# Attention side work joined at seven places a stage, and a mixture-of-experts tail that sums odd experts before plain transposes

## The chip, the cores and the metric

One core of one Trainium2 chip. The metric is the device time of a run in microseconds (us); lower is better.

## The reference

The input is 16 batches of 256 tokens with 64 channels, FP32. A depthwise convolution of five taps with stride 2 gives 128 tokens, which are normalised per channel over batch and time and passed through a PReLU. Then h = h + attention(layernorm(h)), then h = h + experts(layernorm(h)).

```
q, vf, vb = x @ wqv.T + bqv            # 8 heads of 64 each
k = x[:, :, None, :] * wk
a[s, t] = -sum_w |q[s, w] - k[t, w]| / sqrt(64)      # a zero row is appended ahead of the softmax
a = softmax over s;  o = sum over heads of (a @ vf + a^T @ vb)
attention = x + (o * sigmoid(1.702 * o)) @ fan.T + b
experts: six MLPs of three layers 64x64; softmax router of two layers; the two best experts, weighted
```

## The kernel before

The kernel is written by hand: each engine has its own instruction stream in program order, and semaphores tie them together.

**Attention** runs in eight stages S (NG = 8), each for a pair of batches (BG = 2). The L1 distance has no matmul form, so it is written as a sum of relus: for 16 sets k of 4 tokens, ScalarE and VectorE write `relu(q - x)` for all heads into one of three slots of `D` (`relu_piece`, L371 and L372, eight pieces of 128x1024 a set), and PE reduces each set over the channels with 32 matmuls on 32-column parts of the array (`distances`, L1215, 64 records a set). `act_pieces` says which of the eight pieces are ScalarE's: three, or four in some sets. A slot is free again when PE has done the set three before (`set_free`).

While the distances of stage S accumulate in four PSUM banks, the side work of stage S-1 and S+1 passes through the other four, between PE's sets. By the number k of the set that it follows, in the loop over k:

- exponentials and row sums by ScalarE (`exps`, L432) after its pieces 1, 3, 5, 7; VectorE divides (`normalise`, L802 to L806) after its pieces 2, 4, 6, 8;
- PE transposes a quarter of A (`transpose_a`, four transposes, L1243) after sets 2, 4, 6, 8; ScalarE copies it out (`save_at`, L438) after its pieces 5, 7, 9, 11;
- PE multiplies a quarter by V (`mix`, eight matmuls on 64-column halves, L1255) after sets 5, 7, 9, 11;
- query projections of the next stage (`project_q`, L1185) after 8 and 10, `linear_rows` (L1198) after 11, V projections (`project_v`, L1193) after 12 and 13, `linear_part` (L1205) after 15;
- in some stages a layer norm's transposes (`transpose_x`), `project_y`, `transpose_x2` or `router_second` after 6, and `weigh_x` after 11.

VectorE also moves queries and V out of PSUM (`save_q`, `save_v`) and carries convolution statistics, `affine`, `prelu`, layer norms, residuals and the router's arithmetic in its stream, each put after one set's pieces.

**The tail** begins when the last sets are reduced (`last_distances`). It finishes attention for stage 7, then runs 12 units u = (chunk c, expert pair m): `first_layer` (L1311), relu, `second_layer` (L1325), two relus by ScalarE (L501), a product with the router weights by VectorE (`weigh`, L924) that PE has spread over the partitions (`spread_weights`, L1340), and `third_layer` (L1361), which adds the three pairs of a chunk up in PSUM. An odd expert's result has the two batches in exchanged halves, because the 64x64 parts of the array are used crosswise. So `save_y` copies even and odd results apart (L509, and L929 for the last), and `transpose_y` (L1375) brings both back by matmuls, with the identity for the even and a constant `swap` for the odd, adding them in PSUM. `finish` adds the residual and the SP queue stores.

PE's order in iteration u was:

```
first_layer(u+4); second_layer(u+2); third_layer(u-1); spread_weights(u); router work; transpose_y
```

Of the kernel before, what the change touches and what calls it, by code (L numbers as in the profile page):

```python
# [7 lines left out]
ALU = mybir.AluOpType  # L8
# [8 lines left out]
BG = 2  # L17
# [24 lines left out]
for _k, _names in enumerate(([("conv_w", TAPS), ("conv_c", 1), ("gamma_c", 1), ("beta_c", 1), ("alpha_c", 1), ("wk", NH), ("bq", NH),  # L42
# [3 lines left out]
                ("w1", NE // 2 * P), ("w2", NE // 2 * C), ("w3", NE * C), ("pick", NE * P), ("swap", P)])):  # L46
# [30 lines left out]
def build(nc, x_t, cols, cols2, rows, out):  # L77
    with ExitStack() as ctx:
# [86 lines left out]
        yT = D_flat[2][:, 12 * n_unit + NB * C:14 * n_unit + NB * C].rearrange("p (k j n) -> p k j n", k=2, j=2)  # L165
# [100 lines left out]
        y_saved, back_psum = sem("y_saved"), sem("back_psum")  # L266
# [108 lines left out]
        def _(act):  # L375
# [152 lines left out]
            for S in range(NG):  # L528
                for k in range(SETS):
# [59 lines left out]
            for u in range(len(UNITS)):  # L589
# [6 lines left out]
                if u == 1:  # L596
                    save_x2t(2)
                if u == 2:
                    router_hidden(2)
                if u == 4:  # L600
                    router_exp(2, 1)
                    save_cwt(1)
                if u == 5:
                    router_exp(2, 2)
                if u == 8:
                    save_cwt(2)
                if u in (3, 6, 9):
                    save_y(u // 3 - 1)
            save_y(3)

        @block.vector
        def _(dve):
# [362 lines left out]
            for S in range(NG):  # L975
                for k in range(SETS):
                    pieces(S, k)
                    if S == 0:
# [669 lines left out]
```

## Time and profile before

| | before |
|---|---|
| runs | 630.94, 631.0, 633.91 us; median 631.0 |
| profiled execution | 631.03 us, its span 629.1 us |
| PE busy | 618.5 us (98%) |
| VectorE busy | 556.0 us (88%) |
| ScalarE busy | 536.4 us (85%) |
| distances, L1215 | 455.0 us on PE, 8064 records |
| granted TensorE clock | 1.000 over the span |
| chain that ended last | PE 89%, VectorE 8%, DMA 2% |

A timeline row is a stretch of instructions of one line, merged: start, length, engine, line, operation, output and inputs with their shapes, count, and in brackets the idle time ahead and what ended it. A matmul of FP32 leaves two records, a transpose one. Lengths of neighbouring PE rows overlap a little, because matmuls are pipelined; the difference of two starts is what a stretch takes.

### The profile page before, as it was taken

The page shows a single profiled execution, that of the slowest core. Times are in us where ns is not written, and L with a number is a line of the kernel's source. Part 1 is how long each engine was busy: PE and PEld are TensorE (multiplying, and loading weights), DVE is VectorE, ACT ScalarE, POOL GpSimd, SP SyncE. Part 2 cuts the span into 40 slices and gives each one's busy share as a digit, 9 for nine tenths or more (in the row PEclk, how much of TensorE's full clock was granted, in tenths as well). Part 3 has the DMA queues.
Part 4 walks back from the last instruction along what each step waited for, and adds up shares of the span by engine and source line. Part 5 has one row for each costly group of instructions (what it writes and reads, how often), then busy time and mean ns, then how long its engine had stood idle before and what let it go on. Part 6 is the DMA issues. An engine that isn't in the chain of part 4 may idle for free.

```text
span 629.1 us, 21769 instructions
## 1 busy us (share of the span) xinstructions
PE 618.5 (98%) x9757; PEld 365.1 (58%) x9757; DVE 556.0 (88%) x1073; ACT 536.4 (85%) x805; POOL 19.9 (3%) x26
## 2 busy tenths in 40 slices
PE   7999999999999999999999999999999999999997
PEld 7655655655556555655556555665566555664553
DVE  6989899999997799989997899998997799889653
ACT  3999969987999689977999689968999599986672
POOL 2010001000100000000100000001000000001000
PEclk9999999999999999999999999999999999999999
DMA  6000000000000000000000000000000000000001
GB/s 229 3 3 2 2 3 2 2 2 3 2 3 1 2 3 3 3 2 3 2 3 2 2 3 2 2 2 3 2 2 2 2 3 3 2 2 3 1 2 34
DMA packets 3644, 5.50 MB, mean 9 GB/s; under 512 B 2400, under 2 KB 2912, under 8 KB 3424
## 3 DMA queue, kind: packets, MB, share of 16 engines
q1 hardware_dynamic: 2832, 2.72, 1.4%
q8 instruction: 76, 1.25, 0.8%
q10 hardware_dynamic: 720, 1.41, 0.7%
q14 instruction: 16, 0.13, 0.1%
HBM read 3.60 MB, written 0.52 MB: 7 GB/s over the span
## 4 chain that ended last, share of the span: by engine, by line
PE 89%; DVE 8%; DMA 2%; issue 1%; ACT 0%; ACTq 0%; POOL 0%; DVEq 0%
PE ps L1215 65%; PE ps L1255 5%; DVE D L372 5%; PE ps L1243 3%; PE ps L1185 3%; PE ps L1193 3%; DMA const<-cols 2%; PE ps L1235 1%; PE ps L1205 1%; PE ps L1361 1%; PE ps L1311 1%; PE ps L1325 1%; PE ps L1375 1%; PE ps L1198 1%; PE ps L1176 1%
## 5 line engine op out<-in xcount | busy, mean ns | idle before, releaser
L1215 PE MATMUL ps<-D,hot 128*32 128x256 f32 x8064 | 455.0, 380 | 1.4 <-DVE D L372 1.0
L1215 PEld LDWEIGHTS ps<-D,hot 128*32 128x32 f32 x8064 | 252.2, 110 | 187.0 <-issue 23.7
L371 ACT ACTIVATE D<-qn,neg_x 128x1024 f32<-128x1024 f32 x211 | 224.0, 1145 | 10.8 <-PE ps L1215 10.5
L371 ACT ACTIVATE D<-xc,neg_x 128x1024 f32<-128x1024 f32 x202 | 215.4, 1152 | 16.6 <-PE ps L1215 16.4
L372 DVE TENSOR_SCALAR D<-xc,neg_x 128x1024 f32<-128x1024 f32 x310 | 209.7, 750 | 1.8 <-PE ps L1215 1.2
L372 DVE TENSOR_SCALAR D<-qn,neg_x 128x1024 f32<-128x1024 f32 x301 | 203.4, 750 | 2.0 <-PE ps L1215 1.6
L432 ACT ACTIVATE A<-ps,neg_xw 128x128 f32<-128x128 f32 x128 | 44.9, 366 | 6.7 <-PE ps L1235 5.4
L821 DVE TENSOR_TENSOR V<-ps,row 128x512 f32<-128x512 f32 x32 | 20.6, 686 | 9.3 <-PE ps L1193 9.2
L432 ACT ACTIVATION_READ_ACCUMULATOR A<-ps,neg_xw 128x1 f32 x128 | 26.6, 208 | 0.0
L1255 PE MATMUL ps<-AT,V 128*64 128x128 f32 x256 | 26.4, 285 | 0.0
L780 DVE TENSOR_SCALAR xc<-ps,const,inv_wk 128x256 f32<-128x256 f32 x32 | 15.2, 538 | 11.9 <-PE ps L1185 6.0
L1255 PE MATMUL ps<-A,V 128*64 128x128 f32 x256 | 24.9, 273 | 0.0
L444 ACT ACTIVATE lin_row<-ps 128x256 f32<-128x256 f32 x8 | 3.1, 383 | 23.9 <-PE ps L1198 23.9
L806 DVE TENSOR_TENSOR A<-A,rden 128x512 f32<-128x512 f32 x32 | 22.1, 692 | 1.1
L1255 PEld LDWEIGHTS ps<-AT,V 128*64 128x64 f32 x256 | 14.5, 136 | 12.5 <-issue 12.1
L1243 PE MATMUL ps<-const,A 128*128 128x128 f32 x128 | 21.0, 286 | 0.0
L1243 PEld LDWEIGHTS ps<-const,A 128*128 128x128 f32 x128 | 13.4, 140 | 12.9 <-issue 12.5
L438 ACT ACTIVATE AT<-ps 128x512 f32<-128x512 f32 x32 | 19.4, 605 | 0.4 <-PE ps L1243 0.3
L319 POOL TENSOR_TENSOR small<-small,minus_half 128x8 f32<-128x8 f32 (+2 forms) x5 | 9.5, 1896 | 317.7 <-DVE small L748 287.5
L1185 PE MATMUL ps<-XT,const 64*128 64x256 f32 x128 | 18.3, 402 | 0.1
L1193 PE MATMUL ps<-const,XT 64*128 64x512 f32 x64 | 18.1, 641 | 0.0
L924 DVE TENSOR_TENSOR D<-D,ps 128x512 f32<-128x512 f32 x12 | 8.1, 685 | 9.6 <-PE ps L1340 9.1
(182 smaller groups left out, 332.4 us busy)
## 6 DMA issues: line engine op xcount, KB each, us to landing
const<-cols SPq DMA_DIRECT2D x1, 1099.0 KB, 11.3
const<-cols ACTq DMA_DIRECT2D x1, 640.0 KB, 9.8
xc<-x_t SPq DMA_DIRECT2D x1, 520.0 KB, 7.8
row<-rows ACTq DMA_DIRECT2D x1, 512.0 KB, 11.6
out<-D SPq DMA_DIRECT2D x4, 128.0 KB, 2.0
xc<-x_t SPq DMA_DIRECT2D x2, 130.0 KB, 2.6
xc<-x_t SPq DMA_DIRECT2D x1, 260.0 KB, 5.7
row<-rows ACTq DMA_DIRECT2D x1, 149.0 KB, 5.9
```

Source lines behind the costliest of these rows:

```text
L371: return nc.scalar.activation(dst, qn[S % 2][:, :, b, :], ACT.Relu, bias=minus_x)
L372: return nc.vector.tensor_scalar(dst, qn[S % 2][:, :, b, :], minus_x, 0.0, ALU.add, ALU.max)
L432: e = nc.scalar.activation(A[:, hd, b, :], R(G)[:, hd, b * T:(b + 1) * T], ACT.Exp, scale=-0.25, bias=neg_xw[:, at, hd:hd + 1], accum_out= ...
L438: nc.scalar.activation(AT[:, 2 * j:2 * j + 2, :, :], ps[:, side(G + 1, j), :].rearrange("p (h b t) -> p h b t", h=2, b=BG), ACT.Copy).then ...
L780: ins = nc.vector.tensor_scalar(qn[G % 2][:, hd, :, :], ps[:, bank + half, k * GC:(k + 1) * GC].rearrange("p (b t) -> p b t", b=BG), cst(" ...
L806: nc.vector.tensor_tensor(A[:, hs, :, :], A[:, hs, :, :], rden[:, hs, :].unsqueeze(3).to_broadcast([P, 2, BG, T]), ALU.mult).then_inc(a_re ...
L821: ins = nc.vector.tensor_tensor(V[:, b, half, :], ps[:, bank[half], :], rw("bv")[:, 512 * half:512 * half + 512], ALU.add)
L1185: ins = nc.tensor.matmul(ps[:, bank + half, k * GC:(k + 1) * GC], wq[rows, 2 * turn + k, :], XT[rows, BG * G:BG * G + BG, :], start=(k == ...
L1193: ins = nc.tensor.matmul(ps[:, bank[half], :], XT[rows, BG * G + b, :], wv[rows, :], start=True, stop=True, skip_group_check=True)
L1215: ins = nc.tensor.matmul(R(S)[32 * g:32 * g + 32, hd, :], hot[:, hd, at:at + 32], D[:, n % SLOTS, g, hd * GC:(hd + 1) * GC], start=False, ...
L1243: ins = nc.tensor.transpose(ps[:, side(G + 1, j), n * T:(n + 1) * T], A[:, 2 * j + n // 2, n % 2, :], ident)
L1255: ins = nc.tensor.matmul(ps[C * b:C * b + C, side(G + 1), 0:T], V[:, b, d, hd * C:(hd + 1) * C], (AT, A)[d][:, hd, b, :], start=(hd == 0 a ...
```

## The change

Attention: transposes 0 and 1 of a stage follow set 4, transpose 2, mixes 0 and 1 and the occasional side work follow set 7, transpose 3 and the first query projection set 8, the second set 10, mixes 2 and 3 and the linear rows set 11, and both V projections set 13; ScalarE's third and fourth copies come after its pieces 8 and 10, and its share of pieces is dealt out anew. In stage 6 the linear rows stay after set 12, in stage 7 the first V projection does. Three steps of a layer norm (`affine(2, ...)`) move from stage 1 to stage 0.

Tail: the router weights of the odd experts are spread exchanged (`pick` holds `i ^ e % 2`), so that the third layer exchanges back and leaves both results of a chunk in the same halves. ScalarE copies the odd one (`save_odd_y`), VectorE adds it to the even one (`sum_y`), and two plain transposes replace four matmuls; the constant `swap` goes. `third_layer(u)` and `spread_weights(u+1)` are issued an iteration sooner; the router's steps for the last batches, the copies of the weights and `weigh(1)` to `weigh(7)` shift in their streams. `transpose_x2(1)` and its copy go behind the last distances and exponentials.

The core of the diff:

```diff
-        yT = D_flat[2][:, 12 * n_unit + NB * C:14 * n_unit + NB * C].rearrange("p (k j n) -> p k j n", k=2, j=2)
+        yT = D_flat[2][:, 12 * n_unit + NB * C:13 * n_unit + NB * C].rearrange("p (k n) -> p k n", k=2)
+        y_odd = D_flat[2][:, 13 * n_unit + NB * C:13 * n_unit + NB * C + BG * T]
...
         def act_pieces(S, k):
-            four = k in (1, 2, 4, 5, 7, 8, 10, 11, 13, 14) if S == 0 else k in ((14,) if S == 1 else (4, 9, 14))
-            return ((0, 1), (1, 1), (2, 1), (3, 1)) if four else ((0, 1), (2, 1), (3, 1))
+            if S > 1 and k == 6:
+                return ((0, 1), (2, 1))
+            four = {0: (1, 2, 4, 5, 7, 8, 10, 11, 13, 14), 1: (12, 14), 5: (0, 9, 10, 12, 14), 7: (0, 9, 10, 11, 12, 13)}
+            if k in four.get(S, (0, 9, 12, 14)):
+                return ((0, 1), (1, 1), (2, 1), (3, 1))
+            return ((0, 1), (2, 1), (3, 1))
...
-            def save_y(c):
+            def save_odd_y(c):
+
                 act.wait_ge(y_psum, NE // 2 * (c + 1))
-                if c > 1:
-                    act.wait_ge(back_psum, c - 1)
-                for j in range(2 if c + 1 < len(CHUNKS) else 1):
-                    nc.scalar.activation(yT[:, c % 2, j, :], y_psum_of(c)[:, j, :], ACT.Copy).then_inc(y_saved, 1)
+                act.wait_ge(y_saved, c)
+                nc.scalar.activation(y_odd, y_psum_of(c)[:, 1, :], ACT.Copy).then_inc(odd_saved, 1)
...
-                        if k in (5, 7, 9, 11):
-                            save_at(S - 1, k // 2 - 2)
+                        if k in (5, 7, 8, 10):
+                            save_at(S - 1, (5, 7, 8, 10).index(k))
...
             first_relu(0)
-            save_x2t(1)
             exps(NG - 1, 2)
             save_at(NG - 1, 0)
             exps(NG - 1, 3)
+            save_x2t(1)
...
-                if u == 1:
+                if u == 2:
                     save_x2t(2)
-                if u == 2:
+                if u == 3:
                     router_hidden(2)
                 if u == 4:
                     router_exp(2, 1)
+                if u == 5:
                     save_cwt(1)
-                if u == 5:
                     router_exp(2, 2)
-                if u == 8:
+                if u == 7:
                     save_cwt(2)
-                if u in (3, 6, 9):
-                    save_y(u // 3 - 1)
-            save_y(3)
+                if u % 3 == 2:
+                    save_odd_y(u // 3)
...
-            def save_last_y():
-                dve.wait_ge(y_psum, NE // 2 * len(CHUNKS))
-                nc.vector.tensor_copy(yT[:, 1, 1, :], y_psum_of(len(CHUNKS) - 1)[:, 1, :]).then_inc(y_saved, 1)
+            def sum_y(c):
+
+                dve.wait_ge(odd_saved, c + 1)
+                if c > 1:
+                    dve.wait_ge(back_psum, c - 1)
+                y = y_psum_of(c)
+                nc.vector.tensor_tensor(yT[:, c % 2, :], y[:, 0, :], y_odd, ALU.add).then_inc(y_saved, 1)
...
+                        if k == 12:
+                            affine(2, 0)
                         if k == 14:
                             conv_variance(2)
+                            affine(2, 1)
+                            affine(2, 2)
...
-                        if k == 14:
+                        if k == (14 if S + 1 == NG else 15):
                             save_v(S, 1, (side(S, 1), side(S, 2)), 0)
...
+                        for j in {4: (0, 1), 7: (2,)}.get(k, ()):
+                            transpose_a(S - 1, j)
+                        for j in {7: (0, 1), 11: (2, 3)}.get(k, ()):
+                            mix(S - 1, j)
+                        if k == 7:
+                            pe.wait_ge(e_ready, 4 * S)
+                            if S in (1, 2, 4):
+                                transpose_x(S // 2 + 2)
+                            if S == 5:
+                                project_y(0)
+                            if S == 6:
+                                transpose_x2(0)
+                            if S == 7:
+                                router_second(0)
+                        if k == 8:
+                            if S in (1, 2, 4):
+                                pe.wait_ge(neg_x_ready[S // 2 + 2], 2)
+                            if S == 5:
+                                pe.wait_ge(h_ready[0], 1)
+                            if S == 6:
+                                pe.wait_ge(x2t_ready[0], 1)
+                            if S == 7:
+                                pe.wait_ge(logit_read[0], 1)
+                            transpose_a(S - 1, 3)
...
-                            if k == 12:
+                            if k == 13:
                                 pe.wait_ge(q_ready, 2 * (S + 1) + 4)
                                 project_v(S, 1, (side(S, 1), side(S, 2)))
...
                     if c:
-                        pe.wait_ge(y_saved, 2 * c)
+                        pe.wait_ge(y_saved, c)
...
                     for i in range(BG):
-                        rows = slice(C * i, C * i + C)
-                        to = C * (i ^ j)
+                        at = C * (i ^ j)
+                        rows = slice(at, at + C)
...
-                pe.wait_ge(y_saved, 2 * c + 2)
-                for j in range(2):
-                    for g in range(2):
-                        ins = nc.tensor.matmul(ps[:, BACK_BANK, g * P:(g + 1) * P], yT[:, c % 2, j, g * T:(g + 1) * T],
-                                               cst("swap") if j else ident, start=(j == 0 and g == 0), stop=(j == 1),
-                                               skip_group_check=True)
+                pe.wait_ge(y_saved, c + 1)
+                for g in range(2):
+                    ins = nc.tensor.transpose(ps[:, BACK_BANK, g * P:(g + 1) * P], yT[:, c % 2, g * T:(g + 1) * T], ident)
...
             pe.wait_ge(v_ready, 2 * NG)
-            transpose_x2(1)
             first_layer(0)
             last_distances(2)
             transpose_a(NG - 1, 0)
             last_distances(3)
+            transpose_x2(1)
             transpose_a(NG - 1, 1)
...
-            for u in range(len(UNITS) + 1):
+            for u in range(len(UNITS)):
+                if u == 2:
+                    transpose_x2(2)
+                if u == 3:
+                    router_first(2)
+                if u == 4:
+                    router_second(2)
+                if u == 5:
+                    pe.wait_ge(logit_read[2], 1)
+                    transpose_cw(1)
+                if u == 7:
+                    pe.wait_ge(result_ready, 1)
+                    transpose_cw(2)
                 if u + 4 < len(UNITS):
                     first_layer(u + 4)
                 if u + 2 < len(UNITS):
                     second_layer(u + 2)
...
                 if u in (6, 9, 11):
                     transpose_y(u // 3 - 2 if u < 11 else 2)
+                third_layer(u)
+                if u + 1 < len(UNITS) - 2:
+                    spread_weights(u + 1)
+                if u == len(UNITS) - 4:
+                    spread_weights(u + 2)
+                    spread_weights(u + 3)
             transpose_y(3)
...
-    put("swap", slice(0, P), np.roll(np.eye(P, dtype=dt), C, axis=1))
...
-                put_block("pick", slice(one, one + 1), e, i, np.ones((1, C), dt))
+                put_block("pick", slice(one, one + 1), e, i ^ e % 2, np.ones((1, C), dt))
```

VectorE's stream in the tail, new order: `norm_centre`, **`weigh(1)`**, `last_variance(2)`, `router_weights(1)`, `second_scale(2)`, `router_parts(1)`, `weigh(2)`, `weigh(3)`, **`sum_y(0)`**, `router_in(2)`, `weigh(4)`, `router_probabilities(2)`, `router_ranks(2, 0)`, `weigh(5)`, `router_ranks(2, 1)`, `router_weights(2)`, `weigh(6)`, **`sum_y(1)`**, `finish(0)`, `router_parts(2)`, `weigh(7)`, `weigh(8)`, `weigh(9)`, **`sum_y(2)`**, `weigh(10)`, `finish(1)`, `weigh(11)`, `finish(2)`, **`sum_y(3)`**, `finish(3)`.

## Rows read from the trace of the kernel before

**Rows 1.** PE's timeline, stage 3: start us, length us, engine, line, operation, count.

```profile
232.32 10.57 PE L1215 MATMUL ps<-D,hot 128*32 128x256 f32 x192
242.82 0.66 PE L1243 MATMUL ps<-const,A 128*128 128x128 f32 x4
243.41 7.11 PE L1215 MATMUL ps<-D,hot 128*32 128x256 f32 x128
...
251.04 3.66 PE L1215 MATMUL ps<-D,hot 128*32 128x256 f32 x64
254.63 0.44 PE L1255 MATMUL ps<-AT,V 128*64 128x128 f32 x4
...
255.65 3.66 PE L1215 MATMUL ps<-D,hot 128*32 128x256 f32 x64
...
301.63 2.58 PE L1215 MATMUL ps<-D,hot 128*32 128x256 f32 x44
```

**Rows 2.** PE's timeline, stage 2, from the third transposition piece to set 7.

```profile
188.28 0.66 PE L1243 MATMUL ps<-const,A 128*128 128x128 f32 x4
...
189.30 3.66 PE L1215 MATMUL ps<-D,hot 128*32 128x256 f32 x64
```

**Rows 3.** PE's timeline, tail: the last two mix pieces and what follows.

```profile
590.56 0.44 PE L1255 MATMUL ps<-AT,V 128*64 128x128 f32 x4
...
592.46 0.39 PE L1340 MATMUL ps<-cwT_b,pick_b 36*128 36x256 bf16 x2
```

**Rows 4.** VectorE's timeline, stage 5: pieces 5 and 6, a normalise step, pieces 7.

```profile
387.05 6.72 DVE L372 TENSOR_SCALAR D<-xc,neg_x 128x1024 f32<-128x1024 f32 x10
393.68 0.17 DVE L802 TENSOR_SCALAR den<-den 128x4 f32<-128x4 f32 x1
...
394.71 6.71 DVE L372 TENSOR_SCALAR D<-xc,neg_x 128x1024 f32<-128x1024 f32 x10
```

**Rows 5.** PE's timeline, stage 5, set 5.

```profile
391.31 3.66 PE L1215 MATMUL ps<-D,hot 128*32 128x256 f32 x64
```

**Rows 6.** ScalarE's timeline, stage 3: the first of four exponentials, then pieces.

```profile
247.83 0.36 ACT L432 ACTIVATE A<-ps,neg_xw 128x128 f32<-128x128 f32 x1
...
249.68 6.36 ACT L371 ACTIVATE D<-xc,neg_x 128x1024 f32<-128x1024 f32 x6
```

**Rows 7.** VectorE's timeline, the end of stage 0 and the start of stage 1.

```profile
71.57 0.26 DVE L761 COPY neg_xw<-ps 128x16 f32<-128x16 f32 x2 [1.11 <-PE ps L1178]
...
81.33 1.90 DVE L780 TENSOR_SCALAR xc<-ps,const,inv_wk 128x256 f32<-128x256 f32 x4 [0.84 <-PE ps L1185]
...
86.58 0.98 DVE L698 TENSOR_SCALAR tmp<-h,small 128x64 f32<-128x64 f32 x4
...
88.52 3.40 DVE L372 TENSOR_SCALAR D<-xc,neg_x 128x1024 f32<-128x1024 f32 x5
```

**Rows 8.** PE's timeline, stage 1, set 4.

```profile
106.01 3.66 PE L1215 MATMUL ps<-D,hot 128*32 128x256 f32 x64 [0.68 <-DVE D L372]
```

**Rows 9.** PE's timeline, tail: transposes of x2 and of y.

```profile
599.83 0.44 PE L1274 MATMUL ps<-const,tmp 128*128 128x128 f32 x2
600.19 0.66 PE L1311 MATMUL ps<-XT,const 64*64 64x256 f32 x8
...
611.47 1.16 PE L1375 MATMUL ps<-const,D 128*128 128x128 f32 x8
612.56 0.66 PE L1311 MATMUL ps<-XT,const 64*64 64x256 f32 x8
...
625.12 1.13 PE L1375 MATMUL ps<-const,D 128*128 128x128 f32 x8 [0.64 <-DVE D L929]
```

**Rows 10.** ScalarE's timeline, tail: the copies of the weights and two relus.

```profile
607.80 0.38 ACT L477 ACTIVATE cwT_b<-ps 36x256 bf16<-36x256 f32 x1 [0.87 <-PE ps L1297]
...
608.42 0.69 ACT L494 ACTIVATE D<-ps,const 128x512 f32<-128x512 f32 x1
609.01 0.83 ACT L501 ACTIVATE D<-ps,const 128x256 f32<-128x256 f32 x2
```

More of the change, by code:

```diff
@@ L45 @@
                [("fan", P), ("rw1", BG * RH), ("rw2", BG * NE), ("rb1", 1), ("b1", NE // 2), ("b2", NE), ("b3", P),
-                ("w1", NE // 2 * P), ("w2", NE // 2 * C), ("w3", NE * C), ("pick", NE * P), ("swap", P)])):
+                ("w1", NE // 2 * P), ("w2", NE // 2 * C), ("w3", NE * C), ("pick", NE * P)])):
     _at = 0
@@ L1030, in _ @@
                         if k == 0:
-                            affine(2, 0)
-                            affine(2, 1)
-                            affine(2, 2)
-                        if k == 1:
                             prelu(2, 0)
                             prelu(2, 1)
+                        if k == 1:
                             norm_stats(2)
@@ L1105, in _ @@
             norm_centre(LATE[2], late_centred[2])
+            weigh(1)
             last_variance(2)
@@ L1109, in _ @@
             router_parts(1)
-            weigh(1)
             weigh(2)
             weigh(3)
+            sum_y(0)
             router_in(2)
@@ L1118, in _ @@
             router_ranks(2, 1)
+            router_weights(2)
             weigh(6)
-            router_weights(2)
-            weigh(7)
+            sum_y(1)
             finish(0)
             router_parts(2)
+            weigh(7)
             weigh(8)
             weigh(9)
+            sum_y(2)
             weigh(10)
@@ L1129, in _ @@
             finish(2)
-            save_last_y()
+            sum_y(3)
             finish(3)
@@ L1322, in second_layer @@
                     pe.wait_ge(h2_ready, 2 * u)
-                for j, i in ((0, 0), (1, 1), (0, 1), (1, 0)):
-                    rows = slice(C * j, C * j + C)
-                    ins = nc.tensor.matmul(ps[C * i:C * i + C, 2 + j, 0:BG * T], cst("w2")[rows, m * C:(m + 1) * C],
-                                           H1[rows, u, i, :], start=True, stop=True, skip_group_check=True,
-                                           tile_position=(C * j, C * i))
+                for i in range(BG):
+                    for j in range(2):
+                        rows = slice(C * j, C * j + C)
+                        to = C * (i ^ j)
+                        ins = nc.tensor.matmul(ps[to:to + C, 2 + j, 0:BG * T], cst("w2")[rows, m * C:(m + 1) * C],
+                                               H1[rows, u, i, :], start=True, stop=True, skip_group_check=True,
+                                               tile_position=(C * j, to))
                 ins.then_inc(h2_psum, 1)
@@ L1357, in third_layer @@
                     for i in range(BG):
-                        rows = slice(C * i, C * i + C)
-                        to = C * (i ^ j)
+                        at = C * (i ^ j)
+                        rows = slice(at, at + C)
                         e = 2 * m + j
-                        ins = nc.tensor.matmul(y[to:to + C, j, :], cst("w3")[rows, e * C:(e + 1) * C], H2c[rows, u, j, :],
+                        ins = nc.tensor.matmul(y[C * i:C * i + C, j, :], cst("w3")[rows, e * C:(e + 1) * C], H2c[rows, u, j, :],
                                                start=(m == 0 and j == 1), stop=(m == NE // 2 - 1), skip_group_check=True,
-                                               tile_position=(C * i, to))
+                                               tile_position=(at, C * i))
                 ins.then_inc(y_psum, 1)
@@ L1446, in _ @@
                     else:
-                        if k in (2, 4, 6, 8):
-                            transpose_a(S - 1, k // 2 - 1)
-                        if k in (5, 7, 9, 11):
-                            mix(S - 1, (k - 5) // 2)
+                        for j in {4: (0, 1), 7: (2,)}.get(k, ()):
[22 more added lines that the diff above has]
+                            transpose_a(S - 1, 3)
                         if S + 1 < NG:
@@ L1550, in _ @@
                     second_layer(u + 2)
-                if u:
-                    third_layer(u - 1)
-                if 0 < u < len(UNITS) - 2:
-                    spread_weights(u)
-                if u == len(UNITS) - 3:
-                    spread_weights(u + 1)
-                    spread_weights(u + 2)
-                if u == 1:
-                    transpose_x2(2)
-                if u == 2:
-                    router_first(2)
-                if u == 3:
-                    router_second(2)
-                if u == 4:
-                    pe.wait_ge(logit_read[2], 1)
-                    transpose_cw(1)
-                if u == 8:
-                    pe.wait_ge(result_ready, 1)
-                    transpose_cw(2)
                 if u in (6, 9, 11):
                     transpose_y(u // 3 - 2 if u < 11 else 2)
+                third_layer(u)
[4 more added lines that the diff above has]
+                    spread_weights(u + 3)
             transpose_y(3)
```

24 lines of the change are left out of this document (1 added, 23 removed).

## The prediction

> **What bounds the kernel now.** The profiled execution took 631.03 us, of which its span is 629.1; the median of the runs is 631.0, so the sum is made against 631.03 and needs no correction. I read PE's timeline first. In a stage without side work PE goes from one set of distances to the next without a gap: three sets take 10.57 us and two 7.11, so a further set costs 3.46 [rows 1]. The stage lasts 69.31 us (232.32 to 301.63), of which 16 sets are 55.4; the other 13.9 us are transposes, mixes and projections, cut in at twelve places (after sets 2, 4 to 13 and 15), on the same engine. The next thing to see is what a cut costs by itself. A set with other work behind it lasts 3.59 (251.04 to 254.63) in place of 3.46, so 0.13 go to leaving the distances. A transposition piece alone takes 0.59 (242.82 to 243.41), a mix piece alone 1.02 (254.63 to 255.65) [rows 1]. Joined with its like each is cheaper: two groups of four transposes take 1.02 together (188.28 to 189.30) [rows 2], and two mix pieces 1.90 (590.56 to 592.46) [rows 3].
>
> Then I read the two engines that make the pieces, because a PE that runs sooner asks for them sooner. A piece costs VectorE 0.67 (6.72 for ten) and a normalise step 1.03 (393.68 to 394.71). At its tightest, set 5 of stage 5, VectorE ends the pieces at about 390.4 (387.05 plus five of 0.67) and PE takes them up at 391.31: 0.9 us to spare [rows 4, 5]. A piece costs ScalarE 1.06 (6.36 for six); four exponentials and a saved transpose take 1.85 together (247.83 to 249.68) [rows 6], of which I give the transpose 0.5.
>
> **Attention, part by part.** The new order cuts after sets 4, 7, 8, 10, 11, 13 and 15: five cuts fewer in stages 1 to 5, four fewer in stage 6 (its linear rows keep a cut of their own after set 12) and in stage 7 (which has neither query projection nor linear part, and keeps its first V projection after set 12).
> - Leaving the distances: 5 x 0.13 = 0.65, or 0.52 in stages 6 and 7.
> - Transposes 0 and 1 together: 2 x 0.59 - 1.02 = 0.16.
> - Mixes 0 and 1, and 2 and 3: twice (2 x 1.02 - 1.90) = 0.28.
> - The two V projections joined (not in stage 7): no row shows such a pair. It saves between nothing and 0.2 beyond the cut; I take 0.14, from the mix pair, the nearest row. The Trainium skill ("TensorEngine Tiling (Array Packing)", Key Properties) says that changing the tiling mode drains the engine and changing the tile does not; two V projections are one mode, so by that rule the value would be nearer the upper end.
> - The side work that stood joined to transpose 2 (layer-norm transposes, projection, router) now stands behind a mix: 0.59 for the transpose in place of 0.49, so 0.10 back in all stages but 3.
> This makes 1.23 in stage 3, 1.13 in 1, 2, 4 and 5, 1.00 in 6 and 0.86 in 7: 7.6 us. The work itself stays the same.
>
> **What the feeders do.** I walk one stage with these prices, from its set 0 at 0. PE ends set 4 at 17.4, the two transposes at 18.4, and begins sets 6, 7 and 8 at 21.9, 25.3 and 31.4. ScalarE ends its pieces for set 5 and the third group of exponentials at 15.8, and its queue then stands at the first saved transpose until 18.0; it ends pieces 6 (two now, so that this fits) at 20.7, pieces 7 at 23.9, pieces 8 at 29.0. Each is 1.2 to 2.4 ahead. The copies at sets 8 and 10 find their transposes done within 0.6 us of being reached, and what is queued behind them, pieces 9 and 11, is 2.3 and 3.4 ahead of PE. VectorE has one piece less at set 0 and one more at sets 4 and 6. In stages 3, 6 and 7 it stays over 1 us ahead. In stages 2 and 4 the layer norm's steps bring it to within 0.1 at set 7: I take 0.1 lost in each. In stage 5 two residuals and the gating stand in the same stretch, and the walk gives pieces 7 at 25.6 against 25.3: 0.3 lost. Set 11 of that stage has 0.4 left; projection 0 now ends at 32.6, and the residual, the mean and the centring follow it.
>
> In stage 1 three affine steps (1.94, from 86.58 to 88.52) stand on VectorE's queue between its pieces 0 and 1, and PE later waits 0.68 for pieces at 106.01 [rows 7, 8]. They move to stage 0, where VectorE idles 1.11 after its pieces 13 and 0.84 after its pieces 15 [rows 7], and so cost nothing; were that cover gone they would cost 1.9 there, as they do now. ScalarE is late next: its pieces 4 and 6 come 0.2 to 0.4 after PE wants them. I credit 0.7 for the wait that goes and count this as its bound; the small waits at sets 3, 5 and 7 replace each other. Attention in all: 7.6 + 0.7 - 0.5 = 7.8 us.
>
> **The tail.** Four transposing matmul groups of eight records become plain transposes: 1.09 (611.47 to 612.56) against 0.36 for two (599.83 to 600.19) [rows 9]. Three of them, 2.2 us, lie on PE's path. The Trainium skill ("TensorE: Matmul & The Clock Gate", Terms) has transposes of FP32 four times as fast as matmuls; by that two would take 0.14 and the three save 2.9, but rows go before it. The last one's wait grows: before, both halves are copied side by side and PE starts at 625.12, 0.64 after it ran out of work [rows 9]. Now ScalarE's copy and VectorE's sum follow each other, 0.5 more, and PE takes 0.7 less: 0.2 gained.
>
> Against that stand new waits. The spread of unit 6 is now issued at the end of iteration 5 and needs the router weights' copies, which ScalarE makes after both relus of that iteration: from the end of first_layer(9) 0.59 for the first relu (608.42 to 609.01), 0.7 for the second (0.83 busy, the last of which overlaps) and 0.62 for the copies (607.80 to 608.42), 1.9 in all [rows 10], while PE has second_layer and third_layer, 1.0: PE waits 0.9 to 1.0. VectorE's second variance now stands behind weigh(1), so transpose_x2(2) is 0.4 late. Third layers that begin one iteration sooner fill 0.5 of today's idle time ahead of units 1 and 2; the later bank waits take 0.2. Net +1.1. Moving transpose_x2(1) and its copy behind the last exponentials saves 0.1. Tail: 2.2 + 0.2 + 0.1 - 1.1 = 1.4 us, with -1 to +3 as its ends. The constants lose the 128 swapping columns, on a load that nothing waits for; the reordered second and third layers issue the same matmuls to the same parts of the array: both at nothing.
>
> **The sum.** 631.03 - 7.8 - 1.4 = 621.8 us, 1.5% less. 0.5%, or 3.2 us, is about what a measurement of this kernel can tell from no change.
>
> **The rivals.**
> 1. *The feeders become the bound* at sets 7 and 11, by some 0.5 us in each of seven stages. For it: VectorE's spare time above is 0.1 to 0.3 in three stages, and my walk leaves out every handover. Against: four stages show over 1 us. 621.8 + 3.5 = 625.3.
> 2. *Only the exit from the distances is saved.* If a joined piece costs in attention what one costs alone (the mix pair's row comes from the tail, where other shapes stand around it), 7.6 becomes 4.3 less the 0.6 given back, so 3.7: 625.7. Against: the pair of transposes is a row of a stage.
> 3. *The tail loses.* The relus, the weights' copies and the y copies all pass ScalarE's queue; if each of three chunks waits once, the tail's end of -1 holds: 624.2.
> 4. *Slower: ScalarE stands at its first saved transpose.* It cannot make pieces 6 while it waits, in every one of seven stages. It decides once ScalarE reaches sets 6 or 7 over 1.2 us late against the walk; each microsecond beyond costs a microsecond per stage, so that 1.8 beyond gives 631 - 9.2 + 12.6 = 634.4. For it: a queue in order, and the copy is reached 2.2 us before it can run. Against: that 3 us is nearly three pieces, and the two-piece step at set 6 pays back one.
> 5. *Nothing gained*, each cut's cost reappearing as waits on VectorE: 630.
>
> **How the numbers follow.** 0.64 for the forecast (its own range is 619 to 624, from the V pair, the waits in stages 1, 2, 4 and 5, and a tail that gains 0 to 3), 0.16 for rival 1, 0.06 for rival 2, 0.08 for rival 3, 0.03 for rival 4, 0.03 for rival 5. From the forecast's lower end to past rivals 1 to 3 the range is 618.8 to 626.5. Faster by over 0.5% takes the forecast and rivals 1 to 3, 0.94; within it, rival 5, 0.03; slower, rival 4, 0.03.
>
> **What would show it.** In stage 3 of the new profile: seven cuts, 68.1 us from set 0 to set 0, mix pairs at 1.9, transposes 0 and 1 at 1.0, V pair near 2.0. PE's waits for VectorE's pieces: stage 1 under 0.8, stage 5 near 0.3, the others nearly nothing. Two transposes of y at 0.36, and a wait of near 1 us ahead of the spread of unit 6. I am wrong if PE waits for ScalarE's or VectorE's pieces by more than 0.3 in most stages, or if the tail does not shrink.

## The result, and the profile after

The changed kernel takes 627.35 us (median of 20 runs, 624.27 to 631.59) against 632.77 us for before in the same rounds (630.77 to 633.99). The ratio is 0.9917, with a 95% interval of 0.9902 to 0.9933: faster by 0.8%, where 1.5% was forecast. The median lies above the stated range, which ended at 626.5. The profiled execution took 624.74 us (span 622.7), 6.3 us less than before's 631.03, and 2.6 us under the median of its own runs. Two questions follow: why the profile shows 6.3 us and not 9.2, and why the runs show only 5.4.

The first is answered stage by stage. This is the view by stretches of the changed kernel's profile, each stretch a stage from its set 0 to the next (the last one the tail up to the last finish). The columns are length, then PE, PE's weight loads, VectorE, ScalarE and GpSimd, each with its busy time and its instructions, then the granted clock, the DMA share and GB/s.

```profile
90.19:159.34 69.15, 68.83 (x1155) 41.71 (x1151) 67.15 (x129) 65.50 (x98) 3.40 (x2) 1.00 0.01 2
159.34:229.84 70.50, 70.00 (x1165) 43.13 (x1161) 63.70 (x114) 63.13 (x92) 1.94 (x1) 1.00 0.01 2
229.84:297.80 67.96, 67.96 (x1151) 40.80 (x1147) 63.92 (x114) 61.46 (x89) 0.00 (x0) 1.00 0.01 2
297.80:368.29 70.49, 70.00 (x1165) 43.12 (x1161) 65.27 (x120) 63.66 (x93) 1.94 (x1) 1.00 0.01 2
368.29:438.14 69.85, 69.26 (x1159) 41.64 (x1155) 66.11 (x114) 63.02 (x91) 2.61 (x1) 1.00 0.01 2
438.14:509.05 70.91, 70.91 (x1166) 42.49 (x1163) 62.18 (x106) 63.03 (x92) 0.00 (x0) 1.00 0.01 2
509.05:567.76 58.71, 58.71 (x1000) 35.71 (x996) 53.36 (x99) 55.58 (x82) 1.94 (x1) 1.00 0.01 2
567.76:620.28 52.52, 46.39 (x566) 23.83 (x564) 32.28 (x102) 29.89 (x90) 1.01 (x1) 1.00 0.04 9
```

| us | before | forecast | after | with one thing changed |
|---|---|---|---|---|
| stage 1 | 71.27 | 69.4 | 69.15 | 71.10 with the affine steps back |
| stage 2 | 70.96 | 69.9 | 70.50 | 69.77 with the norm's transposes ahead |
| stage 3 | 69.31 | 68.1 | 67.96 | |
| stage 4 | 70.96 | 69.9 | 70.49 | 69.77, the same |
| stage 5 | 70.20 | 69.4 | 69.85 | 69.05 with the residuals moved |
| stage 6 | 71.96 | 71.0 | 70.91 | |
| stage 7 | 59.72 | 58.9 | 58.71 | |
| tail | 52.24 | 50.8 | 52.52 | 50.45 with the old order |

A stage repeats from one profile of the changed kernel to another within 0.02 us, so these differences are real. Stages 1, 3, 6 and 7 came out as forecast or a little better, stages 2, 4 and 5 gave back half a microsecond each, and the tail, which was to take 1.4 less, took 0.28 more. In stage 3 PE's timeline shows the joins:

```profile
229.84 17.47 PE L1227 MATMUL ps<-D,hot 128*32 128x256 f32 x320
247.24 1.09 PE L1255 MATMUL ps<-const,A 128*128 128x128 f32 x8
248.26 10.57 PE L1227 MATMUL ps<-D,hot 128*32 128x256 f32 x192
258.76 0.66 PE L1255 MATMUL ps<-const,A 128*128 128x128 f32 x4
...
261.25 3.66 PE L1227 MATMUL ps<-D,hot 128*32 128x256 f32 x64
...
287.76 1.99 PE L1205 MATMUL ps<-const,XT 64*128 64x512 f32 x8
289.68 7.11 PE L1227 MATMUL ps<-D,hot 128*32 128x256 f32 x128
```

Sets 0 to 4 now run without a cut, the two transposition pieces take 1.02 (247.24 to 248.26) as in [rows 2], transpose 2 and two mixes 2.49 (258.76 to 261.25: 0.59 and 1.90, as in [rows 1, 3]), and the V pair 1.92 (287.76 to 289.68), 0.20 under two single ones at 1.06 each: the upper end of its bound.

In stage 2 PE waits after the first query projection, and ScalarE's timeline shows for what:

```profile
195.67 1.14 PE L1197 MATMUL ps<-XT,const 64*128 64x256 f32 x8
197.30 3.01 PE L1227 MATMUL ps<-D,hot 128*32 128x256 f32 x52 [0.50 <-ACT D L377]
```

```profile
189.11 0.60 ACT L444 ACTIVATE AT<-ps 128x512 f32<-128x512 f32 x1 [0.89 <-PE ps L1255]
191.60 0.60 ACT L398 ACTIVATE XT<-ps 128x512 f32<-128x512 f32 x1 [1.88 <-PE ps L1179]
192.09 0.77 ACT L403 ACTIVATE neg_x<-ps 64x256 f32<-64x256 f32 x2
192.89 7.39 ACT L377 ACTIVATE D<-qn,neg_x 128x1024 f32<-128x1024 f32 x7
```

ScalarE has its copy of transpose 2 done at 189.7 and then stands 1.88 us until PE has made the layer norm's transposes, which come behind both mixes. Copying them takes until 192.89, and only then do its four pieces for set 9 begin. PE gets them 0.50 late.

In stage 5 it is VectorE at set 7, as forecast, only more (0.59 right ahead of set 7; sets 5 and 6 take 7.70, from 386.72 to 394.42, where two undisturbed take 6.92, so 0.78 in all):

```profile
385.69 1.09 PE L1255 MATMUL ps<-const,A 128*128 128x128 f32 x8
386.72 7.11 PE L1227 MATMUL ps<-D,hot 128*32 128x256 f32 x128
394.42 3.66 PE L1227 MATMUL ps<-D,hot 128*32 128x256 f32 x64 [0.59 <-DVE D L378]
```

And the tail, where before PE waited 0.62, 0.36, 0.15, 0.28, 0.60 and 0.64, as these rows of the changed kernel:

```profile
589.25 0.66 PE L1339 MATMUL ps<-D,const 64*64 64x256 f32 x8 [0.62 <-ACT D L507]
...
594.58 0.44 PE L1286 MATMUL ps<-const,tmp 128*128 128x128 f32 x2 [1.17 <-DVE tmp L858]
...
596.34 0.66 PE L1375 MATMUL ps<-D,const 64*64 64x256 f32 x8 [0.30 <-DVE D L928]
...
602.46 0.66 PE L1375 MATMUL ps<-D,const 64*64 64x256 f32 x8 [0.28 <-DVE D L928]
...
605.79 0.66 PE L1375 MATMUL ps<-D,const 64*64 64x256 f32 x8 [1.00 <-DVE D L928]
...
607.84 0.44 PE L1388 MATMUL ps<-const,D 128*128 128x128 f32 x2
608.52 0.70 PE L1366 MATMUL ps<-xn2x,const 36*128 36x256 f32 x2 [0.24 <-DVE D L937]
...
617.33 0.44 PE L1388 MATMUL ps<-const,D 128*128 128x128 f32 x2
617.70 0.66 PE L1375 MATMUL ps<-D,const 64*64 64x256 f32 x8
619.41 0.41 PE L1388 MATMUL ps<-const,D 128*128 128x128 f32 x2 [1.05 <-DVE D L937]
```

What is to be seen: the waits behind "ACT D L507" for units 1 and 2 have shrunk to one of 0.62, as forecast, and two transposes of y take 0.37 (617.33 to 617.70), where 0.36 was taken from a row and not 0.14. But PE stands 1.17 ahead of transpose_x2(2) (594.58), 1.00 ahead of the third layer of unit 5 (605.79), and 1.05 ahead of the last transposes (0.64 before).

### The profile page after: what moved, and what is told of

Read it like the earlier page. It is cut to its first block, busy times and chain, and to the rows that moved or that the text cites. A ratio compares the mean times of both kernels' runs of the same rounds, so it can differ in the third digit from the quotient of the medians.

```text
span 622.7 us, 21734 instructions
## 1 busy us (share of the span) xinstructions
PE 608.2 (98%) x9733; PEld 368.2 (59%) x9733; DVE 553.7 (89%) x1072; ACT 539.1 (87%) x806; POOL 20.0 (3%) x26
## 4 chain that ended last, share of the span: by engine, by line
PE 76%; DVE 11%; ACT 6%; issue 5%; POOL 0%; ACTq 0%; POOLq 0%; DVEq 0%
PE ps L1227 59%; DVE D L378 7%; PE ps L1267 4%; ACT D L377 4%; PE ps L1197 2%; PE ps L1205 2%; PE ps L1255 2%; PE ps L1217 1%; PE ps L1210 1%; PE ps L1158 1%; PE ps L1188 1%; DVE V L825 1%; PE ps L1375 1%; ACT A L438 0%; POOL small L325 0%
## 5 line engine op out<-in xcount | busy, mean ns | idle before, releaser
L1227 PE MATMUL ps<-D,hot 128*32 128x256 f32 x8064 | 448.6, 380 | 2.3 <-ACT D L377 1.3
L1227 PEld LDWEIGHTS ps<-D,hot 128*32 128x32 f32 x8064 | 257.6, 110 | 183.4 <-issue 18.5
L377 ACT ACTIVATE D<-xc,neg_x 128x1024 f32<-128x1024 f32 x206 | 218.5, 1144 | 3.6 <-PE ps L1227 3.5
L378 DVE TENSOR_SCALAR D<-xc,neg_x 128x1024 f32<-128x1024 f32 x306 | 206.8, 747 | 0.8
L1267 PE MATMUL ps<-A,V 128*64 128x128 f32 x256 | 24.9, 273 | 0.0
L1255 PE MATMUL ps<-const,A 128*128 128x128 f32 x128 | 19.4, 282 | 0.0
L1205 PE MATMUL ps<-const,XT 64*128 64x512 f32 x64 | 16.4, 621 | 0.0
L1267 PEld LDWEIGHTS ps<-A,V 128*64 128x64 f32 x256 | 16.2, 137 | 0.0
L500 ACT ACTIVATE D<-ps,const 128x512 f32<-128x512 f32 x10 | 6.9, 688 | 10.4 <-PE ps L1323 10.4
```

The costliest lines, as they stand in the source:

```text
L377: return nc.scalar.activation(dst, qn[S % 2][:, :, b, :], ACT.Relu, bias=minus_x)
L378: return nc.vector.tensor_scalar(dst, qn[S % 2][:, :, b, :], minus_x, 0.0, ALU.add, ALU.max)
L1205: ins = nc.tensor.matmul(ps[:, bank[half], :], XT[rows, BG * G + b, :], wv[rows, :], start=True, stop=True, skip_group_check=True)
L1227: ins = nc.tensor.matmul(R(S)[32 * g:32 * g + 32, hd, :], hot[:, hd, at:at + 32], D[:, n % SLOTS, g, hd * GC:(hd + 1) * GC], start=False, ...
L1255: ins = nc.tensor.transpose(ps[:, side(G + 1, j), n * T:(n + 1) * T], A[:, 2 * j + n // 2, n % 2, :], ident)
L1267: ins = nc.tensor.matmul(ps[C * b:C * b + C, side(G + 1), 0:T], V[:, b, d, hd * C:(hd + 1) * C], (AT, A)[d][:, hd, b, :], start=(hd == 0 a ...
```

## The experiments

Each was run on a chip with the kernel before beside it; ratios are to it. Stage lengths come from each kernel's profile.

**The two halves apart.** Attention's part with the old tail, and the tail's part with the old attention; there is no shorter diff than the parts of the change themselves.

> The change's attention part alone, with the tail of before. Theory A (the joins pay as priced, and what is missing was lost in waits that the joined order brings: 0.5 us each in stages 2 and 4 where PE waits for ScalarE after set 8, 0.5 in stage 5 for VectorE, and 1.7 in the tail): stages 1 to 7 take 6.6 to 7.0 us less than before and the tail the same as before, so 6.5 to 7.0 us in all, 624.2. Theory B (the tail part gives its 1.4 us as predicted and attention gives less): 4.5 to 5.5 us, 626.

Measured: 625.28 us, ratio 0.9893 [0.9864, 0.9922]; stages 1 to 7 equal to the changed kernel's within 0.01, the tail 52.47. By profile 624.58, so 6.45 less than before. The stages give 6.5, just under theory A's 6.6, and the tail is not the same as before but 0.23 longer: the first stretch of the last distances takes 3.90 us (567.93 to 571.83) where it took 3.68 (574.47 to 578.15). Its cause was not isolated.

> The change's tail part alone, with the attention of before (and of before its dealing of pieces). Theory A: nothing gained, 631 give or take 0.5, since the cheaper transposes of y are given back in waits for transpose_x2(2) and the third layer. Theory B: 1.4 us gained, 629.6.

Measured: 632.83 us, ratio 1.0017 [0.9999, 1.0035], the tail 52.26. The tail's part is worth nothing at all; theory A holds here, and nearly for attention.

> The changed kernel once more on the chip of the others, as their reference. Both theories: a profile within 0.5 us of the first in every stage; 624.5 to 628 by run. If the granted clock of a run lies below 1.0, its span should be longer by the same share of the kernel, and the spread of the runs is the clock's (theory C); if runs with the clock at 1.0 spread as much, it is not.

Measured: 626.63 us, ratio 0.9912 [0.9878, 0.9947]; every stage within 0.02, but the tail 53.87, because the granted clock fell in it (below).

**The order in stages 2 and 4.**

```diff
+                        if k == 7 and S in (1, 2, 4):
+                            pe.wait_ge(e_ready, 4 * S)
+                            transpose_x(S // 2 + 2)
                         for j in {4: (0, 1), 7: (2,)}.get(k, ()):
...
-                            if S in (1, 2, 4):
-                                transpose_x(S // 2 + 2)
```

> The changed kernel with the layer norm's transposes of stages 1, 2 and 4 ahead of transpose 2 in the group behind set 7, in place of behind mix 1. Theory A: ScalarE copies them out 1.9 us sooner, PE's wait of 0.5 for pieces 9 goes, and transpose 2 is joined to its like (0.1): 0.6 to 0.7 us less in each of stages 2 and 4, up to 0.6 in stage 1, 1.3 to 1.9 in all. Rival (the wait is for pieces that ScalarE would bring late anyway): only 0.1 per stage, 0.3.

Measured: 623.75 us, ratio 0.9877 [0.9843, 0.9911]. Stages 2 and 4 take 69.77 each, 0.73 less, stage 1 69.01, 0.14 less: 1.6 in all. It was the order, not ScalarE's load.

**VectorE in stage 5.**

```diff
-                    if S == 5 and k in (2, 4):
+                    if S == 6 and k in (2, 4):
                         residual(k // 2 + 2)
```

> The changed kernel with the two residual additions of stage 5 (1.8 us of VectorE ahead of its pieces 3 and 5) moved to the same places of stage 6, where VectorE is over 1.4 us ahead. Theory A (VectorE is late at set 7 of stage 5 and PE waits 0.77 there): stage 5 takes 69.1 us in place of 69.85, stage 6 stays at 70.9. Rival (the wait comes from normalise or from ScalarE): stage 5 stays, or stage 6 grows by as much.

Measured: stage 5 69.05, 0.80 less, but stage 6 71.36, 0.45 more. Both theories have a part: the residuals' load makes the wait, and stage 6 had not the room that I gave it. (The old dealing, below, also takes 0.48 off stage 5, so the load came from the new dealing as well.) 627.16 us, ratio 0.9902 [0.9872, 0.9932], says little, since the clock fell here too.

**The tail.** First VectorE's order:

```diff
-            weigh(1)
             last_variance(2)
             router_weights(1)
+            weigh(1)
             second_scale(2)
```

> The changed kernel with the second variance and router_weights(1) ahead of weigh(1) on VectorE, where it idles 2.5 us for the spread of unit 1. Theory A (that idle time is why transpose_x2(2) is late and PE stands 1.17 us): the tail from the last distances to the last finish takes 51.4 us in place of 52.5. Rival (the wait is taken over by the third layer, which waits for weigh right behind): 52.0 to 52.5.

Measured: 623.25 us, ratio 0.9858 [0.9833, 0.9883], the tail 51.29: 1.23 less. The waits of 1.17 and 0.30 are gone, and one of 0.63, for ScalarE's copy, is new:

```profile
597.86 0.65 PE L1295 MATMUL ps<-XT,const 128*64 128x256 f32 x2 [0.63 <-ACT XT L465]
```

```diff
             router_probabilities(2)
-            router_ranks(2, 0)
             weigh(5)
+            router_ranks(2, 0)
             router_ranks(2, 1)
...
+                if u == 4:
+                    router_exp(2, 1)
                 if u + 2 < len(UNITS):
                     second_relu(u + 2)
```

> The same as the kernel before it, and weigh(5) ahead of router_ranks(2, 0), and the router's first exponential of unit 4 ahead of the second relus. Theory A (PE's wait of 1.00 us ahead of the third layer of unit 5 is VectorE's order too): a further 0.5 to 1.0 less, 50.5 to 50.9. Rival (the router's chain to the weights of the last batches is then the later one, and PE waits for it ahead of transpose_cw(2)): 51.2 to 51.5.

Measured: 623.66 us, ratio 0.9864 [0.9837, 0.9891], the tail 51.29 again. Neither theory: PE's wait for unit 5 is gone, and in its place, in this kernel's PE timeline, stands the one that the prediction had named, ahead of the spread of unit 6, for the copies of the weights:

```profile
605.46 0.38 PE L1354 MATMUL ps<-cwT_b,pick_b 36*128 36x256 bf16 x2 [1.29 <-ACT xn2x L484]
```

In the changed kernel it was hidden behind the wait for unit 5 (only 0.1 was left of it). Then the old order with the new way of y: ScalarE, VectorE and PE as before, with `save_odd_y` where `save_y` was, `sum_y` behind `weigh(3)`, `weigh(6)`, `weigh(9)` and `weigh(11)`, and the plain transposes.

> The changed attention, and of the change's tail only the exchanged odd experts, the sum on VectorE and the plain transposes; the order of the three engines is that of before. Theory A (the new order of the tail is what eats the gain of the cheaper transposes): the tail takes 50.0 to 50.6 us in place of 52.5. Rival (the longer way of y, ScalarE's copy and then VectorE's sum, eats it, whatever the order): 52.0 to 52.5.

Measured: 624.33 us, ratio 0.9864 [0.9836, 0.9891], the tail 50.45: 2.07 under the changed kernel's. Its reference in the old order is the run with attention's part alone, 52.47, as both have the new attention; before's 52.24 is not. So the new way of y gains 2.0, and the new order loses all of it. Not quite the whole of the rows' saving arrives, as PE now waits for VectorE's sum ahead of the third layer of the last chunk:

```profile
615.46 0.70 PE L1367 MATMUL ps<-xn2x,const 36*128 36x256 f32 x2 [0.38 <-DVE D L938]
```

**The dealing, the copies and the affine steps,** each undone alone. The last of them also puts two `prelu` steps of stage 1 back, from set 0 to set 1.

> The changed kernel with the pieces dealt to ScalarE and VectorE as before (three, and four in sets 4, 9 and 14 of each stage). Theory A (the dealing is what lets ScalarE keep up after its stand at the first saved transpose, but it loads VectorE at set 6 in stages 2, 4 and 5): ScalarE comes to sets 6 and 7 with 0.1 to 0.5 us in stage 3, which stays at 68.0; stages 2 and 4 lose their 0.05-late VectorE at set 7 but ScalarE is as late, 70.5 give or take 0.3; stage 5 69.4 to 69.8. Rival 4 of the prediction (ScalarE's stand decides): stages 2 to 7 each 0.5 to 1 us longer.

Measured (`act_pieces` of before): 627.85 us, ratio 0.9938 [0.9921, 0.9955]. Stages 2 and 4 take 70.41, stage 3 68.03, stage 5 69.37, stage 7 58.85: within 0.15, and stage 5 is 0.48 better. Rival 4 of the prediction has no footing, as ScalarE's stand is absorbed with the old dealing too. The loss is at an end that neither theory named, the last sets of stage 7. The tail takes 56.06, 3.5 more: PE stands 2.05 us for VectorE's last pieces, and the other 1.5 go with the clock, which fell behind that stand (below):

```profile
567.24 1.07 PE L1243 MATMUL ps<-D,hot 128*32 128x256 f32 x16
570.36 4.34 PE L1243 MATMUL ps<-D,hot 128*32 128x256 f32 x48 [2.05 <-DVE D L374]
```

> The changed kernel with ScalarE's third and fourth copies of the transposes after pieces 9 and 11, as before, and not after 8 and 10. Theory A (the copies have 2 us and more to spare on PE's side, and put sooner they only hold pieces 9 back): stages 1, 3, 5, 6, 7 within 0.1 us, stages 2 and 4 up to 0.5 shorter. Rival (the query projection at set 8 needs the third copy, and waits for pieces 9 with it): 0.5 to 1 us longer in each of stages 1 to 6.

Measured (`save_at` after pieces 9 and 11): 633.09 us, ratio 1.0021 [1.0006, 1.0036]. Stages 3, 5 and 7 stay the same, but 1, 2, 4 and 6 take 70.31, 73.72, 72.11 and 72.14: 1.2, 3.2, 1.6 and 1.2 more (half of stage 2's goes with the clock, below; stage 4, which has the same work, shows the loss without it). Theory A fell, and the rival priced it too low and gave it to stages 3 and 5 too. The view of waits shows PE waiting for the copy ahead of the query projection, four times:

```profile
PE ps L1197 <- ACT AT L444: 6.4, 4, 2.1
```

These are the four stages in which ScalarE also copies out a layer norm's transposes at set 8; in the others it reaches the copy in time. Without "a set sooner" the whole change is worth nothing.

> The changed kernel with the three affine steps back in stage 1, between VectorE's pieces 0 and 1. Theory A (they are worth the waits of before, 0.7 to 1.5): stage 1 takes 70.2 to 71.0 us in place of 69.15. Rival (the joins alone make the room, and ScalarE is as late as VectorE there): 69.2 to 69.6.

Measured: 627.77 us, ratio 0.9936 [0.992, 0.9953]; stage 1 takes 71.10 us. Theory A is right to a hair's breadth beyond its range: moving the affine and `prelu` steps is worth 1.95, and the joins alone are worth only 0.17 in that stage, since PE then stands for VectorE five times:

```profile
PE ps L1226 <- DVE D L378: 2.1, 5, 0.7
```

(Stage 5 takes 69.50 here in place of 69.85, which I cannot explain.)

**The repairs together.** `y_only`, the norm's transposes ahead, and the two residuals of stage 5 at its own sets 12 and 14:

```diff
-                    if S == 5 and k in (2, 4):
-                        residual(k // 2 + 2)
+                    if S == 5 and k in (12, 14):
+                        residual(k // 2 - 3)
```

> The changed attention with the layer norm's transposes ahead of transpose 2, the two residuals of stage 5 at its sets 12 and 14, and of the change's tail only the sum and the plain transposes in the old order. Theory A (the waits are separate, so the repairs add): 624.7 less 1.6, 0.8 and 2.1, so 620.2 by profile, 0.983 of before. Rival (one repair's gain is another's wait): 621.5 or more.

Measured: 620.52 us, ratio 0.983 [0.9811, 0.9849], 620.41 by profile; stages 2, 4 and 5 69.79, 69.79 and 69.05, the tail 50.47, stage 6 0.18 longer. The repairs add, and this beats both kernels by 10.6 and 4.3 us by profile.

**The runs above the profile.** Three things spread the runs. The first set begins between 21.8 and 24.9 us by execution (21.94 in the changed kernel's first profile, 24.87 in its third), and before's runs have such levels as well (spans of 629.0 and 630.7). The difference arises in the first convolution, where the same eight records of PE take 1.19 us in the first profile and 2.05 in the third:

```profile
7.42 1.19 PE L1158 MATMUL ps<-A,xc 128*128 128x128 f32 x8
```

```profile
8.14 2.05 PE L1158 MATMUL ps<-A,xc 128*128 128x128 f32 x8
```

From 13.5 us on in the third, such rows have the same length again (1.11 for eight records). That is about the ratio of the two clock levels, though the granted clock reads 1.00 here in both, so it is not shown that the clock is the cause. Second, from 1.8 to 3.3 us of a run lie outside its span. The third is new. The second profile of the changed kernel has these stretches, and these rows on PE:

```profile
595.20:596.00 0.80, 0.77 (x16) 0.25 (x8) 0.74 (x3) 0.39 (x1) 0.00 (x0) 1.00 0.00 0
596.00:598.00 2.00, 1.73 (x11) 0.57 (x12) 0.22 (x1) 1.69 (x5) 0.00 (x0) 0.59 0.00 0
598.00:599.40 1.40, 1.40 (x10) 0.46 (x14) 1.02 (x2) 0.00 (x0) 0.00 (x0) 0.50 0.00 0
599.40:601.00 1.60, 1.60 (x18) 0.65 (x10) 0.00 (x0) 0.97 (x3) 0.00 (x0) 0.88 0.00 0
```

```profile
592.36 0.66 PE L1375 MATMUL ps<-D,const 64*64 64x256 f32 x8
...
594.51 0.44 PE L1286 MATMUL ps<-const,tmp 128*128 128x128 f32 x2 [1.17 <-DVE tmp L858]
...
596.27 1.09 PE L1375 MATMUL ps<-D,const 64*64 64x256 f32 x8 [0.30 <-DVE D L928]
```

The clock fell to its lower level of 1.2 GHz between 596.0 and 598.0 and came back between 599.4 and 601.0, behind a stand of PE of 1.17 us that ended at 594.51; the third layer in between takes 1.03 us (596.27 to 597.30) and not 0.6, and the tail 1.4 us longer. Four profiles show such a fall; in each it begins 0.5 to 1.9 us after PE had stood over 1.1 us (1.17 here, 1.16 with the residuals moved, 2.05 with the old dealing, 2.09 with the late copies), and in each the run's mean clock is 0.997. Not every such stand is followed by one: in the first and third profile of the changed kernel there is none behind the 1.17 and 1.16, and with the late copies none behind a second stand of 2.10 (in every profile the clock falls once more behind PE's last instruction, where it costs nothing). This agrees in kind with the Trainium skill ("TensorE: Matmul & The Clock Gate", Part 1), which has the clock go with how busy PE has been. To test it, five matmuls that nobody reads were put into the stand:

```diff
                 if u == 2:
+                    keep_busy(4, 5)
                     transpose_x2(2)
```

> The changed kernel with five matmuls whose result nobody reads on PE ahead of transpose_x2(2), where it stood idle for 1.17 us. Theory D (PE's stand there is what the fall of the granted clock to 1.2 GHz follows in two of the profiles): no run with a mean clock of 0.997, the highest run under 626.5, and with the clock kept the same tail of 52.5 us or 0.1 more. Rival (the fall has another cause, or comes by itself): runs at 0.997 as often as in the changed kernel beside it.

> The changed kernel beside it, on the same chip in the same rounds. Theory D: some runs with a mean clock of 0.997, each 1.4 us above those of the same start; runs between 624.3 and 628. Rival: as the filled one.

Measured: filled 626.45 us (624.99 to 628.19), no run of six with a mean clock of 0.997; the changed kernel beside it 628.11 us (624.90 to 631.72), three of eight at 0.997 and one at 0.988. The tail is the same 52.5 in both profiles. The highest run, 628.19, is above the 626.5 that theory D allowed; its clock is 0.999, so the other two things suffice for such a time. Over all experiments, the kernels in which PE stands 1.1 us or more between matmuls have 22 of 72 runs at 0.997: the changed kernel 8 of 32, late copies 9 of 10, old dealing 2 of 4, residuals moved 2 of 4, the tail's part 1 of 10, and `x_ahead`, the affine steps back and the tail order (which has another stand, of 1.29) none of four each. Where no stand is over 1.05 (attention only, variance first, y only, best, filled) none of 22 runs was at 0.997, and none of the 46 runs of before beside them was below 0.999. All this speaks for a long stand as what the fall follows; why it follows in some executions only stays open, and six runs of `filled` against eight don't prove it by themselves. What the runs at 0.988 are (some 5 us longer, four of 32) stays open, as no profile fell on one.

## Why the prediction was wrong

**The price of a cut** was right. 0.13, 0.16, 0.28 and 0.14 were forecast as 1.23 for stage 3 and measured at 1.35 (the V pair saves 0.20 beyond its cut and not 0.14). Stages 6 and 7 gave 1.05 and 1.01 against 1.00 and 0.86. The remaining 0.06 stays unexplained. Rival 2, which priced only the exit, is out. Of the 2.9 us between the forecast of 621.8 and the profile's 624.74, stages 2, 4 and 5 make 1.6 and the tail 1.7; the other stages give 0.6 back, and 0.2 lie outside the stages and the tail.

**The walk of the feeders failed** at the sentence that the copies at sets 8 and 10 are reached and "what is queued behind them, pieces 9 and 11, is 2.3 and 3.4 ahead". That held in stage 3, for which it was walked (ScalarE ends pieces 9 at 264.2 and PE takes them up at 266.49, 2.3 later). It was then applied to stages 1, 2 and 4, whose side work hangs another copy on ScalarE at set 8. The diff moves that work a set later and behind both mixes, and I priced its 0.10 on PE but not whom it holds on ScalarE. Cost: a wait of 0.5 in each of stages 2 and 4, and 0.73 came back when the transposes went ahead. The loss up to set 7 was 0.15 there (sets 5 to 7 of stage 2 take 10.66, from 177.76 to 188.42, against 10.51 undisturbed), near the 0.1 forecast for VectorE.

**In stage 5** the mechanism was right and the size off: 0.3 forecast, 0.78 measured. Both the residuals (0.80 back when they move) and the new dealing, which gives VectorE a piece more at sets 4 and 6 (0.48 back without it), stand behind it. That the walk left out every handover on VectorE may be the rest; no run shows that apart. **In stage 1** two errors cancel, which is luck: the affine steps were credited with 0.7 for one visible wait and are worth 1.95 (with the two `prelu` steps), while the joins, priced at 1.13, are worth 0.17 without them.

**The tail** failed in the term "net +1.1". Its gain was nearly right: 2.2 and 0.2 forecast, 2.0 measured in the old order. The rows give 2.16 for three pairs of transposes and 0.3 for the last hop (from the start of the last third layer to the end of the last finish, 2.88 before and 2.58 after), and the new wait of 0.38 for the sum, which the forecast did not have, takes its part back. The new order was to cost 1.1 and costs 2.1, so that the tail did not shrink, which the prediction had named as a sign of being wrong. A further 0.23, the last distances under the new attention, stood in no term. Of its items, the wait ahead of transpose_x2(2) was given 0.4 and is 1.17: the spread of unit 1 comes later than I took it to, and VectorE idles 2.5 us for it. The wait of 1.00 at unit 5 was missed, since VectorE's router arithmetic stands ahead of `weigh(5)`. It covers the wait for the copies that I had priced at 0.9 to 1.0, which shows at 1.29 once the other is taken away.

**The runs against the profile.** The sum was made against 631.03 with no correction. Of before's 20 runs the median is 632.77, 1.7 above, and the changed kernel's lies 2.6 above its own profile. The difference is that of the second question, and it goes with the clock: two of its 20 runs have a mean clock of 0.997 and three 0.988, and the median of the other 15 is 626.2, which is 6.6 under before's. I said nothing of the clock, because the rows of before show none below 1.00.

Rival 3, the tail loses, is nearest to what happened (it gave 624.2; the profile says 624.74), though not through y's copies but through the order. Rival 1, the feeders as the bound, holds in kind and size in three stages of seven (2, 4 and 5), in two of them at set 9 and not at 7 or 11.

## What to carry to other kernels

Joining side work saves its price exactly where the feeders have slack, so walk every kind of stage, not the plain one: the slack per set is read from the trace, and each moved transfer or copy is followed to the queue of the engine that empties it. A reordering that comes along with a cheaper operation wants its own test; here the cheap operation paid 2.0 us and the order cost 2.1. In before PE never stood over 0.7 us from its first set of distances on, and no run of it lost the clock; with new stands of 1.2 to 2.1 us part of the runs did. So compare the granted clock of several runs when a change lets PE stand where it did not.

## What was not expected of the hardware

That the stages of two executions agree within 0.02 us, on a span of 620, while the start differs by up to 3 us, with the first convolution's matmuls at nearly twice their length though the clock reads 1.00; and that one stand of PE of 1.2 us, in a tail that is otherwise busy, is followed by the lower clock in one of three profiles of the same kernel (8 of its 32 runs have the mean clock of that one).
